# Adding two partial-sum chains on GpSimd instead of VectorE in a graph layer with residual norm

## The diff under test

`complete`, the addition of a tile's two chains into `mix_raw`, leaves VectorE's program. GpSimd does it, with the same waits and the same semaphore, after the next tile's `fold` and after a `lo_of_x`, ahead of the `lo_of_mix` of the tile before.

```diff
@@ GpSimd
+            def complete(tile):
+                pool.wait_ge(added, KV * (tile + 1))
+                if tile >= 2:
+                    pool.wait_ge(mix_lo_done, tile - 1)
+                else:
+                    pool.wait_ge(ident_set, 1)
+                nc.gpsimd.tensor_tensor(mix_raw[:, tile % 2], part[:, tile % 2, 0], part[:, tile % 2, 1],
+                                        ALU.add).then_inc(summed, 1)
@@ GpSimd's order
                     fold(w + 1)
                 if w + 9 < TILES:
                     lo_of_x(w + 9)
+                if 0 <= w < TILES:
+                    complete(w)
                 if w >= 1:
                     lo_of_mix(w - 1)
@@ VectorE
-            def complete(tile):
-                dve.wait_ge(added, KV * (tile + 1))
-                if tile >= 2:
-                    dve.wait_ge(mix_lo_done, tile - 1)
-                else:
-                    dve.wait_ge(ident_set, 1)
-                nc.vector.tensor_tensor(mix_raw[:, tile % 2], part[:, tile % 2, 0], part[:, tile % 2, 1],
-                                        ALU.add).then_inc(summed, 1)
@@ VectorE's order
                 if x in node_lo_of:
                     lo_of_node(node_lo_of[x])
-                if x - 1 in burst_of:
-                    complete(burst_of[x - 1])
                 if x in burst_of:
                     combine(burst_of[x], 2)
                     combine(burst_of[x], 3)
```

## The computation

```python
N, D, F, K = 8192, 128, 128, 16          # x: (N, D), adj: (N, N), all float32
node = x @ W1                            # (N, K)
hw = einsum('nc,kcf->nkf', x, W2)        # K products of a row, 128 wide each
mix = einsum('nk,nkf->nf', node, hw)     # their sum, weighted by node
y = relu(adj @ mix + node @ b)
out = layernorm(x + y, axis=-1, eps=1e-05)
```

## Baseline

| | |
|---|---|
| time, median of 3 | 912.65 us (911.53 to 913.01) |
| the profiled execution | 911.48 us, span 909.7 us |
| PE busy | 898.6 us (99%) |
| DVE busy | 855.8 us (94%) |
| ACT busy | 727.8 us (80%) |
| POOL busy | 284.4 us (31%) |
| PE's part of the chain that ended last | 95% |

### Its profile

One profiled execution on the slowest core, in us unless ns is written; L12 is line 12 of the kernel. 1 busy time (PEld: TensorE's weight loads), 2 busy tenths in 40 slices (PEclk: granted clock), 3 DMA queues, 4 the chain that ended last, 5 costly groups with the idle time before them and its releaser, 6 DMA issues.

```text
span 909.7 us, 12922 instructions
## 1 busy us (share of the span) xinstructions
PE 898.6 (99%) x3982; PEld 736.3 (81%) x3982; DVE 855.8 (94%) x1422; ACT 727.8 (80%) x1263; POOL 284.4 (31%) x260
## 2 busy tenths in 40 slices
PE   8999999999999999999999999999999999999997
PEld 5788888888888888888888888888888888888886
DVE  7999999999999999999999989889999999999997
ACT  8888888887777777777777877777788788788784
POOL 6774455554424425345345242223000000000000
PEclk9999999999999999999999999999999999999999
DMA  8076776686887787787877777779999999999992
GB/s 329 28 277 252 278 294 254 261 314 268 319 313 289 293 312 291 290 300 290 307 286 300 289 290 295 296 279 345 403 378 397 409 406 399 411 403 403 408 399 89
DMA packets 44852, 283.04 MB, mean 311 GB/s; under 512 B 4976, under 2 KB 5488, under 8 KB 12016
## 3 DMA queue, kind: packets, MB, share of 16 engines
q1 hardware_dynamic: 42336, 278.09, 79.2%
q10 hardware_dynamic: 2448, 4.13, 1.2%
HBM read 278.00 MB, written 4.19 MB: 310 GB/s over the span
## 4 chain that ended last, share of the span: by engine, by line
PE 95%; DVE 2%; ACT 1%; issue 1%; DMA 0%; DVEq 0%
PE bank L816 25%; PE bank L811 25%; PE bank L813 25%; PE bank L776 6%; PE bank L782 6%; PE bank L777 6%; PE bank L868 1%; DVE part L580 1%; PE bank L750 1%; DVE lo_ring L536 1%; DVE parts L548 0%; PE bank L856 0%; ACT hi_ring L444 0%; ACT scaled L425 0%; DMA acc_sb<-first 0%
## 5 line engine op out<-in xcount | busy, mean ns | idle before, releaser
L536 DVE TENSOR_TENSOR lo_ring<-a_ring,hi_ring 128x1024 fp32r<-128x1024 f32 x512 | 611.2, 1233 | 35.1 <-ACT hi_ring L444 34.1
L444 ACT CAST hi_ring<-a_ring 128x1024 fp32r<-128x1024 f32 x512 | 530.9, 1058 | 114.8 <-PE bank L816 114.3
L811 PE MATMUL bank<-hi_ring,mix_lo 128*128 128x512 f32 x1018 | 397.5, 390 | 0.0
L813 PE MATMUL bank<-hi_ring,mix_hi 128*128 128x512 f32 x1018 | 396.2, 389 | 0.0
L816 PE MATMUL bank<-lo_ring,mix_hi 128*128 128x512 f32 x1018 | 313.6, 389 | 0.2 <-DVE lo_ring L536 0.2
L816 PEld LDWEIGHTS bank<-lo_ring,mix_hi 128*128 128x128 f32 x1018 | 191.0, 188 | 40.6 <-DVE lo_ring L536 0.7
L813 PEld LDWEIGHTS bank<-hi_ring,mix_hi 128*128 128x128 f32 x1018 | 191.1, 188 | 39.2
L811 PEld LDWEIGHTS bank<-hi_ring,mix_lo 128*128 128x128 f32 x1018 | 191.1, 188 | 39.2
L358 POOL TENSOR_TENSOR scaled<-scaled 128x512 f32<-128x512 f32 x64 | 83.4, 1302 | 329.5 <-DVE lo_ring L536 328.8
L425 ACT ACTIVATE scaled<-bank,node 128x128 f32<-128x128 f32 x512 | 146.6, 379 | 17.7 <-PE bank L782 13.4
L580 DVE SCALAR_TENSOR_TENSOR part<-bank,node,part 128x128 f32<-128x128 f32 x384 | 105.0, 342 | 0.6 <-DVE part L580 0.2
(11 more groups left out here) (58 smaller groups left out, 282.9 us busy)
## 6 DMA issues: line engine op xcount, KB each, us to landing
a_ring<-adj SPq DMA_DIRECT2D x256, 1024.0 KB, 5.2
x_blk<-x_rows SPq DMA_DIRECT2D x16, 256.0 KB, 5.4
xT<-x_cols SPq DMA_DIRECT2D x15, 256.0 KB, 4.9
out<-o_sb ACTq DMA_DIRECT2D x15, 256.0 KB, 7.7
acc_sb<-W SPq DMA_DIRECT2D x4, 256.0 KB, 4.1
acc_sb<-first SPq DMA_DIRECT2D x1, 320.0 KB, 3.3
out<-o_sb ACTq DMA_DIRECT2D x1, 128.0 KB, 1.7
acc_sb<-b SPq DMA_DIRECT2D x1, 64.0 KB, 4.6
```

What stands on the lines that cost most here:

```text
L444: nc.scalar.copy(hi_ring[:, x % RING], a_ring[:, i % AR, 2 * (x % 2):2 * (x % 2) + 2]).then_inc(hi_done, 1)
L536: nc.vector.tensor_tensor(lo_ring[:, x % RING], a_ring[:, i % AR, 2 * (x % 2):2 * (x % 2) + 2], hi_ring[:, x % RING], ALU.subtract).then_i ...
L811: nc.tensor.matmul(sums, mix_lo[:, slot(t + n)], hi_ring[:, s, n], start=(x == first[u] and n == 0), stop=False)
L813: nc.tensor.matmul(sums, mix_hi[:, slot(t + n)], hi_ring[:, s, n], start=False, stop=False)
```

## A guess before measuring

The prediction took TensorE as never idle while tiles are mixed and VectorE as nearly full. Early tiles 22 us, later tiles 12 and the start 1, less some 8 for the rings' lead, gave about +26 us: 938 us, 915 to 958.

## Timing with the edit

Slower: a run takes 0.88% more time than it did.

| | before | after |
|---|---|---|
| time, median of 5 | 911.82 us | 919.79 us (919.26 to 920.59) |
| ratio | | 1.0088, 95% interval 1.0077 to 1.0100 |
| span of the profiled execution | 909.7 us | 918.0 us |
| start of the first pair's matmuls | 41.03 us | 40.00 us |
| matmuls from 50 to 600 us | 2428 | 2387 |

The change makes the kernel slower by 8.0 us, 0.9% (the median before is of five executions here, two more than above). The two last rows of the table divide the 8.3 us between the spans. The pairs begin 1.0 us earlier. Between 50 and 600 us TensorE issues 41 matmuls fewer; at its rate before, 550 us / 2428 = 0.227 us each, that is 9.3 us. Together: 9.3 - 1.0 = 8.3 us. Setting the starts of the 3982 matmuls of one trace against those of the other, one by one, gives the same: the kernel after is 1.0 us ahead at the first pair and 8.3 us behind at the end.

The account below looks back on a forecast made before the run.

Parts of the forecast that it names:

- GpSimd's addition is held up for as long as VectorE runs low parts back to back: On GpSimd: the moved addition gets no SBUF access until VectorE turns from its low parts; lower parts had taken 1.45 and 4.03 us.
- ScalarE then waits, and VectorE runs out of high parts: ScalarE stands before the mix's high part until VectorE has no high parts left and idles, about 2.2 us a tile.
- What VectorE loses beyond its slack, TensorE loses once the rings' lead is used up: VectorE's idling beyond its spare time delays the kernel: 22 us early and 12 us later, less some 8 us.
- The balance: The sum of VectorE's losses beyond its slack, the time the rings return and the start: about +26 us.
- the early tiles: About 16 tiles some 8 us apart, each losing 1.4 us beyond VectorE's idle and freed time: 22 us in all.
- the later ones: About 40 tiles some 12 us apart, six in ten taken as blocked, 0.3 us lost on average: 12 us.
- the rings' lead: The lead held in the rings was to return some 8 us of the loss.
- The start may cost 1 us, GpSimd being nearly full: At the kernel's start, where GpSimd is nearly full, the added work may add 1 us.
- The other side: GpSimd slips in between two low parts, ScalarE's waits are covered, TensorE stays full: 912 us; within 0.2% had chance 0.12.

## Review

### Why the direction was right and the size was not

The main cause of the measured 8.0 us: ScalarE stands, in its program's order, before the high part of the mix until GpSimd has made the sum, and its high parts of the matrix, from which VectorE makes the low parts, come late by that; VectorE's chains then end late, and TensorE waits for the product banks that the chains hold. With ScalarE's high part of the mix two steps later in its program, and the sum still on GpSimd, the kernel took 911.14 us, no different from before. With the sum on VectorE and an extra GpSimd addition that nobody needs, it took 912.11 us, and 930.18 us when ScalarE had to wait for that addition too.

- *GpSimd's addition is held up for as long as VectorE runs low parts back to back.* That it is held up was right: it took 1515 ns in the mean, where the shortest took 452 ns, and 38 of 64 were held up, against 40 in the forecast. How long was not: 24 of the 38 ended after about one low part, and in 22 of these VectorE went straight on to another low part. 12 waited for three low parts, up to 3.83 us, and two for two.
- *ScalarE then waits, and VectorE runs out of high parts.* Right in kind: ScalarE's wait for the sum went from 22.9 to 91.3 us. This is the term that was mis-sized: the prediction put 2.2 us of VectorE's idle time to each held-up tile, 16 early ones and six in ten of 40 later ones, 40 tiles and 88 us. VectorE's wait for high parts rose by 19.1 us, from 34.1 to 53.2, where ScalarE's wait rose by 68.4. While ScalarE stands, VectorE can still have high parts in hand: three of them in the longest case, 3.5 us of work.
- *What VectorE loses beyond its slack, TensorE loses once the rings' lead is used up* (the rings hold the high and low parts of six pairs). This step failed. The additions taken from VectorE had been 25.5 us, more than the 19.1 us of new waits, and from 50 to 600 us VectorE was busy 500.9 us, where it had been busy 519.4 us: it had time enough, and TensorE waited for low parts 0.2 us, as before. The loss came through timing within single tiles. TensorE's products need the banks of the tile before, the chains that empty them stand in VectorE's order behind the late low parts, and that path has less lead than the rings. From 50 to 600 us TensorE waited there nine times, where it had not waited at all, and by the count of its matmuls it lost 9.3 us. The balance had put 22 us on the early tiles and 12 us on the later ones, and gave 8 us back for the rings' lead, a figure from no row; about 3 us were lost up to 165 us and about 6.5 us from there on.
- *The start may cost 1 us, GpSimd being nearly full.* Wrong in sign: the first pair began 1.0 us earlier, at 40.00 against 41.03 us. What set it is not tested.
- *The other side, that the rings' lead covers ScalarE's waits.* It was true for the low parts, and not for the chains.

So 26 us had been forecast and 8.0 us came. The mechanism as far as ScalarE's wait was right; the loss behind it was worked out as a balance of VectorE's time, where the run shows a path with a lead of its own. So the direction came out right by a last step that the prediction did not have.

### What to carry to other kernels

When work moves to an idle engine, look first at who waits for the result and what stands behind that wait in the waiting engine's program: the same addition, just as slow, cost nothing once ScalarE asked for it two steps later, and 18.1 us when ScalarE had to wait for a copy of it. To size such a wait, follow each thing that the busiest engine takes from the delayed one: here the low parts had lead enough, and the product banks had not. The Trainium skill (Perfetto Trace Analysis, Optimizing Scalar/DVE Operations) warns that moving operations between GpSimd and VectorE might not help. The trace agrees: the operation took 398 ns on VectorE and 1515 ns on GpSimd, and the kernel 8.0 us more. Still, its slowness alone cost nothing: with the sum on GpSimd and asked for two steps later the kernel took 911.14 us, against 911.72 us before.

### What the runs showed of the hardware

A GpSimd addition of two SBUF operands was held up when it met a VectorE low part (also two SBUF operands, 1.2 us each). In the kernel after, all 38 additions of 1.31 us and more began while a low part ran or within 0.03 us ahead of one. The 26 of 0.45 to 0.47 us began while VectorE was idle or at an instruction that reads PSUM. How long it was held up differed: of two that began 0.16 us behind the start of a low part, with another low part to follow, one (at 573.85 us) ended after that one instruction, in 1.45 us, and the other (at 514.71 us) only after three run back to back, in 3.65 us. In the first case the next low part took 1.48 us and not 1.2. An extra addition of 128x8 elements took 248 ns in the median and 3784 ns at most. By the Trainium skill (SBUF — State Buffer, Who interferes with whom), a VectorE instruction with two SBUF inputs and a GpSimd instruction that reads SBUF block each other, the first one holding a shared port for the whole of its instruction. The 1.45 us agree with that; the 3.65 us are longer than one instruction, so here the blocked engine did not always get its turn at the next boundary. What decides between the two was not tried.
